# Which engine scales the staged expert weights in the first feed-forward stage

## The edit

VectorE keeps the f16 copy of a chunk. The scaling of the staged f32 in place moves to ScalarE, at the end of the turn of the tile after the one in which VectorE makes the copy; the fourth chunk's falls into the next batch's first tile, the last one's behind the stage's last tile. A new semaphore orders the two.

```diff
+        WEIGHTS_AT = (1, 4, 6, 7)
...
+                def weights(b, ch):
+                    act.wait_ge(sem("whi_cast"), 4 * b + ch + 1)
+                    A.mul(wstg[:, ch, :], wstg[:, ch, :], WS).then_inc(sem("whi_done"), 1)
...
                         multiply(k, t, first)
                         evacuate(k, t, first)
+                        if t - 1 in WEIGHTS_AT:
+                            weights(b, WEIGHTS_AT.index(t - 1))
+                        if t == 0 and b:
+                            weights(b - 1, len(WEIGHTS_AT) - 1)
                         if t == 1:
                             xq_copy(b, 1)
...
                 for n in range(LAGS["evacuate"]):
                     multiply(NT + n, TB + n)
                     evacuate(NT + n, TB + n)
+                weights(B - 1, len(WEIGHTS_AT) - 1)
...
-            WEIGHTS_AT = (1, 4, 6, 7)
...
-                            link(V_.tensor_scalar(WE[:, b, c0:c0 + M], wstg[:, ch, :], WS, None, ALU.mult))
-                            V_.tensor_scalar(wstg[:, ch, :], wstg[:, ch, :], WS, None, ALU.mult).then_inc(sem("whi_done"), 1)
+                            V_.tensor_scalar(WE[:, b, c0:c0 + M], wstg[:, ch, :], WS, None, ALU.mult).then_inc(sem("whi_cast"), 1)
```

## The program it belongs to

```python
def bitlinear(x, w, b):                      # first feed-forward part
    xn = rmsnorm(x)
    return einsum('bsi,oi->bso', activation_quant(xn), weight_quant(w)) + b
h = gelu(bitlinear(layernorm(x), w1, b1))
x = x + tanh(g_ffn[0]) * bitlinear(h, w2, b2)
...
for e in range(E):                           # second: the experts
    w_e = sum(where(top_i == e, top_v, 0.0))
    h = gelu(einsum('bsh,mh->bsm', x, W1[e]) + b1[e])
    out = out + (einsum('bsm,hm->bsh', h, W2[e]) + b2[e]) * w_e[..., None]
```

## Baseline

| | us |
|---|---|
| median of 3 runs (lowest to highest) | 1227.89 (1226.43 to 1229.75) |
| the profiled execution, its time | 1228.98 |
| its span | 1226.6 |
| VectorE busy in the span | 891.4 |
| ScalarE busy | 587.4 |
| GpSimd busy | 675.0 |
| TensorE busy (matmul) | 1038.5 |
| the first feed-forward stage, in the span | about 287 to 454 |

### Its profile

The page is one execution under the profiler, slowest core; times in us unless marked ns, Lnnn a source line. Parts: engine busy times, 40 slices in busy tenths (PEclk is TensorE's granted clock), DMA queues, the critical chain, the costliest instruction groups (busy, mean ns, idle before and its releaser), DMA issues.

```text
span 1226.6 us, 28513 instructions
## 1 busy us (share of the span) xinstructions
PE 1038.5 (85%) x9427; PEld 745.9 (61%) x9428; DVE 891.4 (73%) x1998; ACT 587.4 (48%) x1091; POOL 675.0 (55%) x614
## 2 busy tenths in 40 slices
PE   6678888768888885788888764699999999999997
PEld 2345555444444452355555454588888888888886
DVE  3877888786999968677887677466666666666664
ACT  1456665546878873566666462123332233223321
POOL 4257777766677754567777600244444445444544
PEclk7799999999999896899999865699999999999999
DMA  9011111104111110021111276222232223223231
GB/s 304 10 36 36 36 36 35 57 36 134 42 52 52 53 35 1 20 68 53 53 53 52 70 237 214 71 38 43 46 44 44 48 46 47 43 44 52 43 43 18
DMA packets 55964, 74.98 MB, mean 61 GB/s; under 512 B 11154, under 2 KB 44308, under 8 KB 55764
## 3 DMA queue, kind: packets, MB, share of 16 engines
q1 hardware_dynamic: 40724, 54.52, 13.8%
q0 software_dynamic: 15168, 19.50, 10.0%
HBM read 48.69 MB, written 27.13 MB: 62 GB/s over the span
## 4 chain that ended last, share of the span: by engine, by line
PE 53%; DVE 26%; POOL 9%; issue 6%; ACT 4%; DMA 2%; SPq 1%; POOLq 0%; DVEq 0%; ACTq 0%
PE ps L805 17%; PE ps L819 16%; DVE WE L1156 5%; POOL WE L1661 2%; PE ps L510 2%; DVE area L1230 2%; DVE WE L1398 2%; PE ps L578 2%; DVE WE L1139 2%; PE ps L793 1%; POOL area L1692 1%; PE ps L561 1%; PE ps L563 1%; PE ps L562 1%; PE ps L564 1%
## 5 line engine op out<-in xcount | busy, mean ns | idle before, releaser
L1046 ACT ACTIVATE X<-ps,b1t 128x256 f32<-128x256 f32 x312 | 130.7, 470 | 329.2 <-PE ps L805 329.2
L1814 POOL DMA_INDIRECT out<-area x78 | 124.7, 1599 | 207.0 <-issue 188.0
L805 PE MATMUL ps<-area,WE 128*128 128x256 f16 x1872 | 215.7, 275 | 5.6 <-DVE area L1545 3.4
L819 PE MATMUL ps<-WE,X 128*128 x1872 | 210.6, 273 | 0.0
L805 PEld LDWEIGHTS ps<-area,WE 128*128 x1872 | 183.2, 99 | 34.9 <-issue 11.0
L819 PEld LDWEIGHTS ps<-WE,X 128*128 128x128 f16 x1872 | 181.6, 98 | 20.3
L1692 POOL TENSOR_TENSOR area<-WE,area 128x512 f16<-128x512 f32 (+1 forms) x112 | 134.4, 1202 | 92.9 <-ACT WE L885 91.3
L882 ACT ACTIVATE area<-ps 128x512 f16<-128x512 f32 (+1 forms) x160 | 96.0, 600 | 108.0 <-PE ps L564 107.4
L1806 POOL DMA_INDIRECT area<-rows,area x82 | 83.6, 1019 | 89.1 <-DVE area L1534 55.0
L1156 DVE TENSOR_REDUCE WE<-ps 128x8 bf16<-128x616 f32 x128 | 101.3, 797 | 37.2 <-PE ps L510 36.5
L578 PEld LDWEIGHTS ps<-WE,area 128*128 128x128 f16 (+1 forms) x1920 | 67.9, 97 | 73.0 <-DVE area L1230 26.2
(11 more groups left out here) (227 smaller groups left out, 1994.5 us busy)
## 6 DMA issues: line engine op xcount, KB each, us to landing
area<-ew SPq DMA_DIRECT2D x24, 512.0 KB, 3.8
WE<-late SPq DMA_DIRECT2D x16, 512.0 KB, 7.1
WE<-ew SPq DMA_DIRECT2D x8, 512.0 KB, 5.3
late<-WE SPq DMA_DIRECT2D x8, 512.0 KB, 3.0
late<-area SPq DMA_DIRECT2D x8, 512.0 KB, 2.9
out<-X SPq DMA_DIRECT2D x8, 512.0 KB, 4.6
rows<-area SPq DMA_DIRECT2D x8, 512.0 KB, 4.0
X<-x SPq DMA_DIRECT2D x3, 1024.0 KB, 11.4
```

What stands on the lines that cost most here:

```text
L805: last = T.matmul(ps[:, H1 + q, (m % 2) * ST:(m % 2 + 1) * ST], lw, xsT[:, par, w, c, :], start=n == 0, stop=n == 5)
L819: last = T.matmul(ps[:, YB2[s_], 0:D], hid[:, par, w, m * ST + s_ * P:m * ST + (s_ + 1) * P], rw, start=n == 0, stop=n == 3 * MC - 1)
L1046: last = A.activation(gel[:, q, v * ST:(v + 1) * ST], ps[:, 1 + q, v * ST:(v + 1) * ST], ACT.Gelu, bias=b1t[:, bass.ds(e * MC + 2 * q + v, ...
L1814: G.indirect_dma_start(out, bass.IndirectOffsetOnAxis(ap=scatter_now[:, par, s_:s_ + 1], axis=0), yb[:, par, s_, :], None, bounds_check=B ...
```

## On the chip

The edit saved 0.54% of the run time.

The changed kernel takes 1220.73 us, the median of 5 runs (1219.06 to 1222.09), against 1227.89 us before. The ratio is 0.9946 with a 95% interval of 0.9923 to 0.9969: 0.3 to 0.8% faster, 7.2 us between the medians. The profiled execution took 1221.26 us, its span is 1219.0 us. In the span VectorE's busy time falls from 891.4 to 858.9 us, ScalarE's rises from 587.4 to 600.1 us.

The account below looks back on a forecast made before the run. VectorE was taken to bound the stage's first three batches, ScalarE the last; 10 us won there and 3.5 us lost in the last sum to -6.5 us, 1221.4 us, range 1213 to 1230.

Parts of the forecast that it names:

- VectorE bounds the first three batches, with the scaling on the path: First feed-forward stage: VectorE, busy 40.62 of 42 us in the third batch, bounds three batches; in-place scaling takes 8.8 us there.
- ScalarE becomes the bound: First three batches: four added passes raise ScalarE from 33.96 to about 38.4 us; with some 2 us of waits, 40.3 us.
- Three batches win 3.3 us each, 10 us in all: First three batches of the stage: each falls from 43.56 to 40.3 us, 3.3 us less, 10 us in three.
- The last batch loses 3.5 us: Last batch, chain on ScalarE: removal gives nothing, four passes cost about 4 x 1.1 - 1 of slack = 3.5 us.
- GpSimd's later release costs nothing: GpSimd's subtraction, released later by ScalarE than by VectorE: no cost, as the weights' low half isn't wanted until the experts.
- The way to the slower side: First three batches held by GpSimd-VectorE exchange and ScalarE's chain, last pays 3.5 to 4.4 us: 1232 us; slower 0.14.
- the mean of 2200 ns: In-place scaling (line 1421) on VectorE: 2200 ns each, 8.8 us in the third batch's stretch.
- the forecast 31.8 us: Third batch: VectorE's need without the scaling, 40.62 - 8.8 = 31.8 us, so that it no longer bounds.

## Afterwards

### Why the prediction was right

The main cause: VectorE bounded the second and the third of the stage's four batches, and its sixteen scalings of the staged weights in place took 30.8 us of its time in the stage, 8.8 us in each of these two. With the scaling removed from both engines the stage is 18.5 us shorter (150.6 against 169.1 us) and the kernel takes 1209.5 us; with VectorE's time kept by row maxima in place of the scaling it takes 1231.6 us. The sixteen passes on ScalarE, which bounds the stage once VectorE doesn't, take 12.2 of the 18.5 us back. That leaves 6.3 us in the stage, of 7.2 us between the medians (1220.73 after 1227.89; 1221.4 was forecast, -6.5 us).

- **VectorE bounds the first three batches, with the scaling on the path: right for two of them.** The second and the third batch, where VectorE had been busy 42.08 of 43.50 and 43.09 of 44.50 us, fell from 43.6 and 44.4 to 38.9 us. In the first it was busy only 32.29 of 38.30 us.
- **ScalarE becomes the bound: right, with a term too large.** Forecast were 38.4 us of work and some 2 us of waits, 40.3 us a batch. ScalarE was busy 38.44 us in the third batch, as forecast, but with 0.4 us of waits: its waits before had been for VectorE's scales and for TensorE's products (3.6 and 2.9 us in the third batch) and both went. The forecast had left them standing as an exchange between engines. That 38.4 met 38.44 is partly luck: its base of 33.96 us was read over 42 us that weren't a whole batch, and over the whole third batch before ScalarE was busy 35.56 of 44.50 us; the passes added less than was assumed, because instructions that follow each other at once overlap and a busy time counts the overlap once.
- **Three batches win 3.3 us each, 10 us in all: the sum right, the shares wrong.** They won 0.2, 4.7 and 5.5 us, 10.4 in all. In the first batch the removal alone wins 4.0 us, but the passes cost 3.9 there (each good to about 1 us). One of the three passes waits 2.2 us for VectorE's copy, which waits for the first weights to land (5.3 us of VectorE). The forecast took the first batch to last 43.56 us like the others, without looking at its own waits; it had lasted 38.3. Two errors, the waits and the first batch, cancelled: that the sum came out is luck.
- **The last batch loses 3.5 us: right, measured 4.1.** With four passes added there to the kernel before, that batch grew by 3.0 us; with its chunks back on VectorE in the changed kernel it shrank from 46.9 to 43.7 us, and the kernel took 1215.9 us. A pass costs the chain 0.95 us; the 1.1 us assumed from a neighbouring row is a duration (the passes' own is 1.05 us), and successive instructions overlap.
- **GpSimd's later release costs nothing: right.** GpSimd's subtraction waited 17.6 us for ScalarE in nine places, and the trace shows nothing that waited for the subtraction.
- **The way to the slower side** (VectorE's time turns into waits on GpSimd and the middle batches keep their length) did not come.
- **Not seen: why the scaling was so long.** The forecast took the mean of 2200 ns as the instruction's cost. Alone it takes 0.69 us, and 19.7 of the 30.8 us were waiting for GpSimd. The wait can move: with the scaling simply removed, VectorE's rounding of the next batch's activations rose from 531 to 1028 ns each and VectorE stayed busy 36.73 of 38 us; with the scaling on ScalarE that rounding fell to 349 ns, since no GpSimd pass over 128x1024 then ran beside it. So the removal and the passes are not two independent terms, though their sum came out. That VectorE's 32.11 us in the third batch lie so near the forecast 31.8 owes something to this shift too.

### What to carry to other kernels

Moving work off the bounding engine is worth the difference of two prices: what the path loses there, up to the next engine's limit, less what the work costs where the receiving engine already bounds. Add it up stage by stage, the first and the last one with their own waits; here the last batch gave back 4.1 of 10.4 us, and leaving that batch's work on the old engine was faster (medians 1215.9 against 1220.7 us; 3.2 us of it shown in the stage). When an instruction's shortest and median durations differ by a factor (693 and 2504 ns here), look at what the other engines run beside it before taking the mean as its cost.

### What the runs showed of the hardware

A VectorE pass over 128x1024 f32 in place takes 0.69 us with no large GpSimd pass beside it (six instances) and 2.50 to 2.88 us beside one over 128x1024 (ten), ending about 0.55 us behind it. The f16 copy of a chunk, 0.68 to 0.70 us in every instance before, is delayed in the same way after the change (1.38 us at 391.33 us of the trace, begun within GpSimd's pass from 390.03 to 392.16). Row maxima over the same chunk never were delayed: 1219 to 1222 ns in 32 instances, 22 of them beside a GpSimd pass over 128x1024. ScalarE's scaling passes took 1043 to 1057 ns, but none of the sixteen ran beside such a pass, so they don't show whether one would be delayed. The Trainium skill, "VectorE: DVE Perf Modes", section "Mode 2×_2P — use both read ports for one tensor", says that a one-source operation may read its tensor through both ports, at two elements a cycle; the 0.69 us of the scaling against 1.22 us of the maximum over as many elements agrees with it. The other way round, VectorE's f16 copy holds GpSimd back: the addition of the bias takes 2.35 to 2.37 us and the subtraction 2.12 to 2.17 us, but 2.88 to 2.89 and 2.65 to 2.67 us where the copy has begun at most 0.01 us before them, with the scaling and without it. That the scaling in place does so isn't seen in any run.
